# One norm for all 32 tiles, gamma on GpSimd, other places for weight copies, gathers and adds in an mLSTM + MoE kernel

## What was changed

The head norm becomes one pass of 35 steps over all 32 tiles: eight sums (pieces of four tiles), 19 small steps on 128 columns, eight products with the coefficient. Its squares lie in `xn`, its small tiles in the room of `cm`. The product with gamma is done by GpSimd in four groups, counted by `s_gm`. `copy_w` on VectorE ends at block 7 (SOLO 34 becomes 8); from block 8 on ScalarE copies the whole weight tile. The nine gathers stand one behind each of the row scatters 18 to 26. GpSimd's drains in the loop are gone, five of eight pieces of the last sum are GpSimd's (three before), and products, adds, joins and token indices have other places.

```diff
@@ -53,19 +53,23 @@
     GROUPS = [(0, 4), (4, 4), (8, 4), (12, 4)]
     NPC = 8
     TP = T // NPC
-    NSTEPS = 25
-    SQUARES_AT = {1: (0, 1), 7: (2,), 8: (3,), 12: (4,), 13: (5,), 18: (6,), 19: (7,)}
+    NSTEPS = 35
+    SMALL = 27
+    SQUARES_AT = {1: (0,), 2: (1,), 3: (2, 3), 4: (4,), 5: (5,), 6: (6, 7)}
+    STEPS_AT = {2: 1, 3: 1, 4: 2, 5: 1, 6: 2, 7: 1, 8: 5, 9: 5, 10: 5, 11: 4, 12: 2, 13: 2, 14: 2, 15: 2}
+    GAMMA_AT = {11: 0, 12: 1, 14: 2, 15: 3}
     LATE = 9
     JL = NBLK - LATE
     CL = JL // CH
-    SOLO = 34
-    PRODUCTS_AT = {33: (0, 1, 2), 34: (3, 4), 35: (5, 6), 36: (7,)}
-    ADDS_AT = {34: (1,), 35: (3,), 36: (5, 6), 37: (7,)}
-    POOL_ADDS = (0, 2, 4)
-    JOINS_AT = {37: (0, 1), 38: (2,), 39: (3, 4), 40: (5, 6, 7, 8)}
-    TOKENS_AT = {CH * c + 1: (c,) for c in range(CL - 1)}
-    TOKENS_AT.update({26: (9, 10), 27: (11,), 28: (12,)})
-    GATHERS_AT = {27: (0,), 28: (1,), 29: (2, 3, 4)}
+    SOLO = 8
+    PRODUCTS_AT = {33: (0, 1), 34: (2, 3), 35: (4, 5), 36: (6, 7)}
+    ADDS_AT = {37: (5, 6, 7)}
+    POOL_ADDS = (0, 1, 2, 3, 4)
+    JOINS_AT = {37: (0,), 38: (1, 2), 39: (3, 4), 40: (5, 6, 7, 8)}
+    TOKENS_AT = {CH * c + 1: (c,) for c in range(6)}
+    TOKENS_AT.update({17: (6, 7), 18: (8,), 20: (9,), 22: (10,), 25: (11,), 28: (12,)})
+    GATHERS_AT = {18 + i: (i,) for i in range(LATE)}
+    ROWS_AT = {8: (0,), 9: (1, 2, 3)}
     assert JL % CH == 0
     SCAT_AT = [0, 0] + [b for b in range(2, 14) for _ in range(2 if b in (2, 3, 4, 5, 7, 9) else 3)]
     assert len(SCAT_AT) == T
@@ -104,7 +108,6 @@
         yg = xnT[:, :].rearrange("p (t d) -> p t d", d=D)
         u_flat = u_all[:, :, :, :].rearrange("p t h c -> p (t h c)")
         gx = u_flat[:, 0:LATE * 2 * D].rearrange("p (i c) -> p i c", c=2 * D)
-        lz = u_flat[:, LATE * 2 * D:LATE * 3 * D].rearrange("p (i d) -> p i d", d=D)
         wc = sb("wc", [P, 3, H2])
         xsT = sb("xsT", [P, 2, D])
         w2_sb = sb("w2_sb", [P, E * HC * D])
@@ -188,11 +191,9 @@
         fdiff = ffn[R:P, 8 * D:8 * D + S]
         pick = dflat[:, 1536:2304].bitcast(BF16).rearrange("p (j n m) -> p j n m", j=NBS, n=3)
 
-        sqs = [cflat[:, i * GT * D:(i + 1) * GT * D].rearrange("p (t h d) -> p t h d", t=GT, h=NH) for i in range(2)]
-        ssum = sb("ssum", [P, GT * NH])
-        den = sb("den", [P, GT * NH])
-        rden = sb("rden", [P, GT * NH])
-        coef = sb("coef", [P, GT * NH])
+        sq = xn[:, :, :].rearrange("p t (h d) -> p t h d", h=NH)
+        ssum, den, rden, coef, nveps, na, nb_, ny, ny2 = [cflat[:, n * T * NH:(n + 1) * T * NH] for n in range(9)]
+        lz = cflat[:, 9 * T * NH:9 * T * NH + LATE * D].rearrange("p (i d) -> p i d", d=D)
 
 
         ys_sb = ffn[:, 0:2 * CH * D].rearrange("p (i n d) -> p i n d", i=2, n=CH)
@@ -320,6 +321,7 @@
         s_xr = sem("s_xr")
         s_gamma = sem("s_gamma")
         s_yz = sem("s_yz")
+        s_gm = sem("s_gm")
         s_sx = sem("s_sx")
         s_gx = [sem(f"s_gx{i}") for i in range(LATE)]
         s_late = sem("s_late")
@@ -363,7 +365,7 @@
                          zeros[:, :].unsqueeze(1).to_broadcast([P, T * D // S, S])).then_inc(s_yz, 16)
 
             def s_rows(g):
-                sp.wait_ge(s_norm, NSTEPS * (g + 1))
+                sp.wait_ge(s_gm, g + 1)
                 b0, nb = GROUPS[g]
                 for b in range(b0, b0 + nb):
                     sp.dma_start(sx_t[b][:, :, 0:D], xn[:, 2 * b:2 * b + 2, :]).then_inc(s_sx, 16)
@@ -384,8 +386,8 @@
                     sp.wait_ge(s_xr, 16 * NPC)
                     for b in range(B):
                         sp.dma_start(sx_t[b][:, :, D:2 * D], x_sb[:, 2 * b:2 * b + 2, :]).then_inc(s_sx, 16)
-                if c in (6, 8, 10, 12):
-                    s_rows((c - 6) // 2)
+                for g in ROWS_AT.get(c, ()):
+                    s_rows(g)
 
             for i in range(NX):
                 sp.wait_ge(s_yst[i], 16 * CH * len(range(i, CL, NX)))
@@ -503,26 +505,26 @@
                 pool.wait_ge(s_prod, g + 1)
                 pool.tensor_tensor(yg[:, ts, :], yg[:, ts, :], x_sb[:, ts, :], ALU.add).then_inc(s_finp, 1)
 
-            pool.drain()
+            def scaled(g):
+                ts = slice(GT * g, GT * (g + 1))
+                pool.wait_ge(s_gamma, 2)
+                pool.wait_ge(s_norm, SMALL + 2 * (g + 1))
+                pool.tensor_tensor(xn[:, ts, :], xn[:, ts, :], gamma[:, :].unsqueeze(1).to_broadcast([P, GT, D]), ALU.mult).then_inc(s_gm, 1)
+
             pool.wait_ge(s_yz, 16)
             for j in range(JL):
-                if j in (6, 12, 18, 24):
-                    pool.drain()
                 pool.wait_ge(s_ye, j + 1)
                 pool.wait_ge(s_idx, j // CH + 1)
                 pool.indirect_dma_start(y_dram, bass.IndirectOffsetOnAxis(ap=idx[:, j:j + 1], axis=0),
                     ys_sb[:, j // CH % 2, j % CH, :], None, bounds_check=NTOK - 1, oob_is_err=False).then_inc(s_yst[j // CH % NX], 16)
+                if j in GAMMA_AT:
+                    scaled(GAMMA_AT[j])
                 for i in GATHERS_AT.get(j, ()):
-                    pool.wait_ge(s_norm, NSTEPS * len(GROUPS))
+                    pool.wait_ge(s_norm, NSTEPS)
                     pool.wait_ge(s_sx, 16 * 2 * B)
                     gather(i)
-            add_x(0)
-            gather(5)
-            add_x(2)
-            gather(6)
-            add_x(4)
-            gather(7)
-            gather(8)
+            for g in POOL_ADDS:
+                add_x(g)
             pool.wait_ge(s_out, 16 * NPC)
             for i in range(LATE):
                 pool.wait_ge(s_late, i + 1)
@@ -677,15 +679,11 @@
                 act.activation(xsT[0:P - 1, :, :].rearrange("p j t -> p (j t)"), bank[7][0:P - 1, 2 * P:4 * P], ACT.Copy).then_inc(s_xse, 2)
 
             def squares(i):
-                g, half = i // 2, i % 2
-                b0, nb = GROUPS[g]
-                t0 = half * GT // 2
+                ts = slice(4 * i, 4 * i + 4)
+                act.wait_ge(s_scat, 16 * T)
                 act.wait_ge(s_ut, B)
-                act.wait_ge(s_lc, (b0 + nb) // 2)
-                if g >= 2:
-                    act.wait_ge(s_norm, NSTEPS * (g - 1))
-                act.activation(sqs[g % 2][:, t0:t0 + GT // 2, :, :],
-                               u_all[:, 2 * b0 + t0:2 * b0 + t0 + GT // 2, :, 1:DA], ACT.Square).then_inc(s_sq, 1)
+                act.wait_ge(s_lc, i + 1)
+                act.activation(sq[:, ts, :, :], u_all[:, ts, :, 1:DA], ACT.Square).then_inc(s_sq, 1)
 
             def gate(j):
                 act.wait_ge(s_hg, j + 1)
@@ -773,15 +771,15 @@
                         nxt.then_inc(s_chain, 1)
                 dve.wait_ge(s_chain, chain[0])
 
-            def rsqrt_steps(v, n):
-
-                a, b, y, y2 = ra[:, 0:n], rb_[:, 0:n], ry[:, 0:n], ry2[:, 0:n]
-                yield dve.tensor_scalar(a.bitcast(I32), v.bitcast(I32), 1, None, ALU.logical_shift_right)
-                yield dve.tensor_scalar(y.bitcast(I32), a.bitcast(I32), -1.0, float(0x5F3759DF), ALU.mult, ALU.add)
+            def rsqrt_steps(v):
+
+                y, y2 = ny, ny2
+                yield dve.tensor_scalar(na.bitcast(I32), v.bitcast(I32), 1, None, ALU.logical_shift_right)
+                yield dve.tensor_scalar(y.bitcast(I32), na.bitcast(I32), -1.0, float(0x5F3759DF), ALU.mult, ALU.add)
                 for _ in range(3):
-                    yield dve.tensor_tensor(a, y, y, ALU.mult)
-                    yield dve.scalar_tensor_tensor(b, a, -0.5, v, ALU.mult, ALU.mult)
-                    yield dve.scalar_tensor_tensor(y2, b, 1.5, y, ALU.add, ALU.mult)
+                    yield dve.tensor_tensor(na, y, y, ALU.mult)
+                    yield dve.scalar_tensor_tensor(nb_, na, -0.5, v, ALU.mult, ALU.mult)
+                    yield dve.scalar_tensor_tensor(y2, nb_, 1.5, y, ALU.add, ALU.mult)
                     y, y2 = y2, y
                 return y
 
@@ -995,48 +993,29 @@
                     if B - 4 < b < B - 1:
                         copy_w(b - B + 4)
                 product(0)
-            def normalise(g):
-
-
-
-                b0, nb = GROUPS[g]
-                nt = 2 * nb
-                n = nt * NH
-                uv = u_all[:, 2 * b0:2 * b0 + nt, :, 1:DA]
-                rs = u_all[:, 2 * b0:2 * b0 + nt, :, 0]
-                sq = sqs[g % 2]
-                halves = [(i * nt // 2, (i + 1) * nt // 2) for i in range(2)]
-                for i, (a, b) in enumerate(halves):
-                    dve.wait_ge(s_sq, 2 * g + i + 1)
-                    yield dve.tensor_reduce(ssum[:, a * NH:b * NH], sq[:, a:b, :, :], AX.X, ALU.add)
-
+            def normalise():
+                pieces = [slice(4 * i, 4 * i + 4) for i in range(T // 4)]
+                cols = [slice(4 * i * NH, (4 * i + 4) * NH) for i in range(T // 4)]
+                rs = u_all[:, :, :, 0]
+                dve.wait_ge(s_ut, B)
+                for i, (ts, cs) in enumerate(zip(pieces, cols)):
```

(52 more changed lines are left out.)

## The computation

```python
B, S, D = 16, 256, 128; NH, DH, HIDDEN, E = 4, 32, 512, 8
x = L0_attn_x
xn = layernorm(x)
s = attn(xn)      # gated linear attention in 4 heads, divided by a normaliser, then per head:
                  #   (h - mean) / sqrt(var + 1e-5) * (1 + ln_w)
g = silu(ffn(xn)) # each token goes to the top-1 expert of 8: h = x @ w1[i] + b1[i]
                  #   a, g = split(h); y = (a * sigmoid(g)) @ w2[i] + b2[i]
out = x + s * g
```

## Baseline

| | |
|---|---|
| time, median of 3 (lowest, highest) | 234.89 us (234.28, 236.07) |
| profiled execution, its own time | 233.89 us |
| its span | 232.0 us |
| busy share: PE, DVE, ACT, POOL | 88%, 73%, 59%, 47% |
| mean granted TensorE clock | 0.969 |
| chain that ended last, by engine | DVE 28%, PE 26%, issue 16%, POOL 12%, DVEq 8%, DMA 6% |

### Its profile

One profiled execution on the slowest core, in us unless ns is written; L12 is line 12 of the kernel. 1 busy time (PEld: TensorE's weight loads), 2 busy tenths in 40 slices (PEclk: granted clock), 3 DMA queues, 4 the chain that ended last, 5 costly groups with the idle time before them and its releaser, 6 DMA issues.

```text
span 232.0 us, 6076 instructions
## 1 busy us (share of the span) xinstructions
PE 204.5 (88%) x1790; PEld 166.8 (72%) x1790; DVE 169.5 (73%) x509; ACT 137.9 (59%) x318; POOL 108.3 (47%) x142
## 2 busy tenths in 40 slices
PE   8998989899999999999979998998999899969400
PEld 6887654455555557999969888897888899959300
DVE  6998699686877885566787688669667865499830
ACT  2398758898888787655544563474445465753200
POOL 5667930665777740013322331332233357694374
PEclk9999999999999999999999999999999999999755
DMA  6999999931999114105840775102311311876310
GB/s 170 331 361 417 355 206 211 209 106 40 308 354 312 49 52 135 34 16 161 281 130 26 214 211 149 56 24 71 90 51 48 101 43 53 245 263 211 105 37 9
DMA packets 34817, 36.21 MB, mean 156 GB/s; under 512 B 4118, under 2 KB 29727, under 8 KB 34785
## 3 DMA queue, kind: packets, MB, share of 16 engines
q1 hardware_dynamic: 29762, 26.71, 35.3%
q0 software_dynamic: 3856, 9.02, 15.6%
q10 hardware_dynamic: 1168, 0.10, 0.4%
HBM read 21.17 MB, written 15.63 MB: 159 GB/s over the span
## 4 chain that ended last, share of the span: by engine, by line
DVE 28%; PE 26%; issue 16%; POOL 12%; DVEq 8%; DMA 6%; ACT 1%; POOLq 1%; ACTq 0%; SPq 0%
POOL xs_sorted L492 8%; PE bank L1319 6%; DVE dm L1078 5%; PE bank L1310 5%; DVEq L947 3%; PE head_bank L1310 3%; DVEq L1082 3%; DVE stats L793 3%; DMA xnT<-y_tokens 2%; PE bank L1280 2%; POOL out_x L529 2%; PE head_bank L1268 2%; PE bank L1197 1%; DVE cm L1026 1%; DMA x_sb<-in_L_attn_x 1%
## 5 line engine op out<-in xcount | busy, mean ns | idle before, releaser
L513 POOL DMA_INDIRECT y_tokens<-ffn,idx x30 | 30.2, 1008 | 78.3 <-DVE ffn L1097 73.9
L1319 PE MATMUL bank<-w_sb,dm 128*128 x312 | 42.9, 281 | 4.7 <-DVE dm L1078 4.1
L1310 PE MATMUL bank<-xsT,wc 128*128 128x128 f32 x320 | 42.0, 279 | 4.1 <-DVE wc L950 4.0
L1319 PEld LDWEIGHTS bank<-w_sb,dm 128*128 128x128 f32 x312 | 38.3, 193 | 6.4 <-issue 6.3
L1310 PEld LDWEIGHTS bank<-xsT,wc 128*128 128x128 f32 x320 | 38.2, 192 | 6.4 <-DVE wc L950 6.0
L492 POOL DMA_INDIRECT xs_sorted<-xn,pos x32 | 31.4, 982 | 21.9 <-DVE pos L930 9.3
L1310 PE MATMUL head_bank<-xsT,wc 128*128 128x128 f32 x304 | 39.8, 279 | 1.4 <-DVE wc L950 1.1
L1310 PEld LDWEIGHTS head_bank<-xsT,wc 128*128 128x128 f32 x304 | 36.3, 192 | 3.3 <-DVE wc L950 2.6
L958 DVE TENSOR_TENSOR cm<-dm,head_bank 128x1024 f32<-128x1024 f32 (+1 forms) x32 | 29.1, 951 | 11.1 <-PE head_bank L1268 10.0
L701 ACT ACTIVATE ffn<-ffn 128x128 f32<-128x128 f32 x39 | 12.0, 307 | 38.5 <-DVE ffn L1086 38.5
L666 ACT ACTIVATE wc<-w_sb 128x512 f32 (+1 forms) x39 | 26.7, 685 | 11.5 <-issue 11.2
(11 more groups left out here) (189 smaller groups left out, 349.0 us busy)
## 6 DMA issues: line engine op xcount, KB each, us to landing
x_sb<-in_L_attn_x SPq DMA_DIRECT2D x16, 256.0 KB, 4.9
w_sb<-in_L_ffn_w SPq DMA_DIRECT2D x8, 512.0 KB, 8.6
w_sb<-negated_rows POOLq DMA_DIRECT2D x8, 508.0 KB
xs_sb<-xs_sorted SPq DMA_DIRECT2D x13, 192.0 KB, 2.6
xs_sorted<-b_sb SPq DMA_DIRECT2D x1, 2048.0 KB, 11.2
y_tokens<-zeros SPq DMA_DIRECT2D x1, 2048.0 KB
s_and_x<-xn SPq DMA_DIRECT2D x16, 128.0 KB
s_and_x<-x_sb SPq DMA_DIRECT2D x16, 128.0 KB
```

Of the source, the lines that this page charges most:

```text
L513: pool.indirect_dma_start(y_dram, bass.IndirectOffsetOnAxis(ap=idx[:, j:j + 1], axis=0), ys_sb[:, j // CH % 2, j % CH, :], None, bounds_ch ...
L1310: last = pe.matmul(bank[2 * (j % 2) + k][:, c * P:(c + 1) * P], wc[:, j % 3, m:m + P], xsT[:, j % 2, :], start=True, stop=True)
L1319: last = pe.matmul(bank[6 + j % 2][:, 0:D], uT[:, j % 2, c, :], w2_sb[:, bass.ds(e * (HC * D) + c * D, D)], start=(c == 0), stop=(c == HC ...
```

## Timing with the edit

Change in run time: -3.3%.

| | before | changed |
|---|---|---|
| time, median (lowest, highest) | 234.79 us (234.28, 236.07) | 227.21 us (226.57, 227.83) |
| profiled execution, its own time | 233.89 us | 226.57 us |
| its span | 232.0 us | 224.7 us |
| ratio of the times, 95% interval | | 0.9669 (0.9615 to 0.9722) |

The change makes the kernel 3.3% faster, 7.6 us by the medians; 12.3 us had been forecast. The medians here are of four runs. Further down each ratio is taken to runs of the kernel before made beside that experiment; their median was 233.95 us for the first four experiments and 235.87 us for the last two.

What follows compares the result with a forecast made beforehand. The prediction took TensorE, 2.79 us a block, as the expert loop's floor, with VectorE stretching blocks to 3.22. Its terms, -14.1 + 2.5 - 0.5, about -12 us, led to 222.5 us, range 218 to 228.

Steps and rivals of the forecast that it cites:

- The direction: Whole kernel: faster by over 1%, chance 0.93; within 1%, 0.03; slower, 0.04.
- the loop's term: Expert loop, blocks 0 to 33: VectorE's work stretches blocks from 2.79 to 3.22 us; 14.1 us to be had.
- the term for the end: Tail behind block 33, 33.8 us: gains about 0.5 us, despite three adds at its end.
- 2.5 given back: Expert loop: 2.5 us of the gain lost to GpSimd's work beside VectorE and to blocks 8 to 15.
- ScalarE with whole copies: Expert loop: whole copies of 1.06 us, with other work about 2.2 of 2.79 us a block, keep TensorE's pace.
- The strongest way to the other side: Expert loop: ScalarE's whole copies and GpSimd's late gathers pace it at 3.3 us a block; 237.5 us; slower, chance 0.04.
- GpSimd against VectorE: Expert loop: gamma product about 2.9 us on GpSimd; a gate product beside a GpSimd add took 1.64 us, others 0.28.
- The other reason of the forecast: Tail behind block 33: last scatter no longer queued behind gathers, part of the gain of about 0.5 us.

Runs made afterwards that it cites:

- the first four experiments: Changed kernel with five drains back, 225.75 us; with one drain behind the last add, 221.11; kernel before without drains, 240.03; changed kernel with gamma on VectorE, 226.31.
- the last two: Changed kernel with half weight copies of blocks 8 to 33 back on VectorE, 231.95 us; kernel before with only SOLO 8, 224.98 us.

## Review

### Why the size was missed, and what made the kernel faster

The forecast was 222.5 us (218 to 228; its terms add up to 222.8); 227.21 were measured, against 234.79 before. The direction, the loop's term and its reason were right, the term for the end was wrong. The measured time lies only 0.8 us inside the range.

**The loop, right.** The forecast said that VectorE with its weight copies and norm steps stretches the blocks from 2.79 us, which TensorE needs, to 3.22, and that 14.1 us less 2.5 given back, 11.6, would come from the loop. From VectorE's product of block 0 to that of block 33 it was 106.15 us before and 94.60 after: 11.55. This is the main cause of the gain: VectorE no longer sets the pace. The main part of it is the weight copies: in the kernel before, with ScalarE making the whole weight copies from block 8 on and nothing else changed, the distance was 95.4 us (10.8 won) and the time 224.98 us, ratio 0.9563 with an interval of 0.9502 to 0.9625. With everything else changed and half of each copy left on VectorE it was 99.2 us (7.0 won) and 231.95 us, ratio 0.9839 (0.9774 to 0.9905). The two parts relieve the same limit and together cannot win more than the 14.1 us down to 33 times 2.79, 92.1 us; that is why 10.8 and 7.0 do not add up. They won 11.5, and not 14.1, mostly because GpSimd's gamma products hold VectorE, which cost 2.0 us. All that the change holds beside the copies added 0.8 us to what the copies alone brought the loop.

**ScalarE with whole copies, right.** It was to hold the pace with 1.06 us copies, and it did: VectorE's products of blocks 19 and 33 are 39.03 us apart, 14 times 2.79. The strongest way to the other side, a loop held at 3.3 us a block by ScalarE's copies and GpSimd's gathers, did not come.

**GpSimd against VectorE, right in kind; that the size came out is partly luck.** The 2.5 us given back were a rough allowance for gate products (128x128, two inputs in SBUF) held beside GpSimd's work and for the blocks 8 to 15, crowded with norm steps. The loop ended 2.5 us above its floor. While GpSimd multiplied by gamma for 2.4 us (about 2.9 had been expected), three gate products took 2.46 to 3.08 us instead of 0.28. With gamma on VectorE this was gone and block 33 came 1.97 us earlier; the other 0.5 us are all that is left for the crowded blocks and the rest. The Trainium skill, SBUF — State Buffer, section "Who interferes with whom", says that a VectorE instruction with two SBUF inputs contends with a GpSimd instruction that reads SBUF, and that the contention is an exclusive lock. The trace agrees: a gate product lasted 2.46 us beside a gamma product of 2.39 us, while a product with one input in PSUM kept its 0.68 us beside a GpSimd add. It was the gate product that was held each time, also where it is recorded 0.18 and 0.55 us ahead of the gamma product; GpSimd was issuing a scatter at that moment, and the runs do not part the two.

**The end, the step that failed.** The forecast had the tail behind block 33, 33.8 us, gain about 0.5. It lost 4.2: 33.85 us before, 38.01 after. Its parts:

- From block 33's product to block 34's 5.24 us became 3.43. Before, three products with the rows loaded from DRAM stood here, the third behind a wait of 1.06 us, and now two: that is the 1.8 won. The other reason of the forecast, the last row scatter no longer behind gathers, does not show in this part, as the load began 1.07 us ahead of block 33's product before and 0.64 after.
- Blocks 34 to 37: 10.05 became 9.63.
- From block 37's product to the first output scatter 4.80 became 6.22, 1.4 lost: three adds of VectorE stand there where one stood, and the last of them ends 1.2 us later behind block 37's product.
- The nine output scatters: 11.4 and 11.2.
- From the end of the last scatter to the end of the span 2.4 us became 7.5.

That last term, 5.2 us lost, was not in the sum at all; without it the tail would have gained 1.0, not far from the 0.5. The diff takes five drains of GpSimd out; I read them as waits off the path and priced them at nothing. But a drain there is work put off: with none in the program the drain at the exit had 88 DMAs of GpSimd behind it and ended 7.2 us behind the last scatter, with 24 it was 2.1. The kernel before without its drains took 240.03 us, ratio 1.0237 (1.0172 to 1.0301); the changed kernel with one drain put where GpSimd waits anyway took 221.11 us, ratio 0.9456 (0.9391 to 0.9522). The changed kernel with all five drains back had the short exit too, but took 225.75 us, as one of them now delayed the row scatters and block 34's product came 3.9 us later. With a term of about 5 us for the exit the forecast of 222.5 would have been about 227.5.

**What the other parts were worth.** The stalls that GpSimd's gamma makes show no clear cost in the measured time: with gamma on VectorE block 33 came 1.97 us earlier, but block 34 waited for the rows loaded from DRAM and stood 98.08 us behind block 0, against 98.03, and the time was 226.31 us, ratio 0.9638 (0.9572 to 0.9704), against 0.9669 (0.9615 to 0.9722) for the change. Not tried was one drain in idle time together with the copies alone or with gamma on VectorE. The other moves of the diff (gathers, joins, token indices, the one norm by itself) were not tried one by one.

### What to carry to other kernels

Price what a diff takes away like what it adds: the work of a drain that is gone in the middle comes back at the exit unless another drain, in idle time, takes it. When two parts relieve the same engine, measure each alone before both are kept; here one constant brought all but 0.8 us of the loop's gain, and the kernel with it alone took 224.98 us, the whole change 227.21. And before a stall in a loop is priced, look for the second path that ends at the same place, here the scatter and load of the rows, since the stall can hide behind it.

### What the runs showed that was not expected

GpSimd's drain takes time by the number of DMAs issued on it since the last drain. In the kernel before, the first drain has 40 DMAs behind it, the last of them at 83.52 us (timeline and source view):

```profile
83.52 0.97 POOL L492 DMA_INDIRECT xs_sorted<-xn,pos  x1 [0.30 <-issue]
```

```profile
L506 POOLq DRAIN  x1: 9128/9128/9128, 78.7 to 78.7; - x1
```

It ended at 87.8, 3.3 us behind GpSimd's last instruction. With 79 DMAs a drain ended 6.5 us behind, with 88 it was 7.2: 0.083 us for each DMA in all three. For few DMAs this does not hold: with 24 it was 2.1 us, with 18 1.9, with 9 1.6, and the drains inside the loop of the kernel before, with 6 each, ended 1.5 to 2.6 us behind. What sets these is not shown; it may be the landing of the last DMA, as an output scatter landed 2.2 to 2.3 us after its issue. In the changed kernel no engine was at work and no DMA moved data from 218.5 us to the end of the drain at 224.4. Whether the length goes by DMAs or by their descriptors was not tried.
